# A fused attention and LSTM kernel: the f16 high part of each GELU made by VectorE instead of a second GELU on ScalarE

## The chip, the cores and the metric

The kernel runs on one core of one Trainium2 chip. The metric is the time of one execution on the device in microseconds. Five engines work beside each other and wait for each other through semaphores: TensorE (PE in the profile; PEld is its weight load), VectorE (DVE), ScalarE (ACT), GpSimd (POOL) and SyncE (SP), which issues the DMAs.

## The reference

For 16 batches of 256 tokens with 256 features: a mixture of experts (one shared expert and two of four routed ones, each a two-layer MLP with a tanh GELU), attention with rotary embedding over 16 heads, a residual, then an LSTM over the tokens and a routed adapter layer.

```python
for e in range(E):
    h = jax.nn.gelu(context_c @ ew1[e] + eb1[e], approximate=True)
    y = h @ ew2[e] + eb2[e]
    out = out + w_be[:, e][:, None, None] * mask[e][None, :, None] * y
shared = jax.nn.gelu(context_c @ sw1 + sb1, approximate=True) @ sw2 + sb2
...
x = x + attention(moe(x, cond))
def step(carry, xw_t):                      # LSTM, one step a token
    a = xw_t + prev_h @ Wh
    ...
x = x + adapter_ffn(lstm(x, cond))
```

All is computed to f32 accuracy: each matmul operand is kept as an f16 high part and an f16 low part (value minus high part), and three products are added (high x high, low x high, high x low).

## The kernel before

The loop is a software pipeline over batches. Pass b does the experts of batch b, the attention of batch b-1 ("early"), the projection and the input product of the LSTM for batch b-2 ("late"), and 16 LSTM steps spread over the pass, whose recurrence runs at its own pace. Passes 0 to 2 are written out, passes 3 to 14 are a loop of six iterations of two passes each, and the passes from 15 to 18 are written out; passes 16 to 18 have no experts. So 16 passes have experts, and passes 2 to 15 have experts with early and late work.

A pass is cut into 48 halves, and the three expert slabs (j = 0 shared, 1 and 2 routed) take 16 halves each: TensorE does layer 1 of a group of two hidden chunks (128 x 256 each) in two halves, four groups a slab, then layer 2 in eight halves. Tables written by hand (PE_AT, ACT_AT, DVE_AT) say at which half each engine does every other piece; each engine's order is fixed by them. An LSTM step comes every third half. On VectorE it has three parts (LA: add the recurrent product, LC: the cell state, LH: the hidden state), and the pieces of the three halves are put in front of LA, between LA and LC, between LC and LH, and behind LH.

What the change touches:
- GE on ScalarE (L941 to L952). Layer 1 of a group stands in one of two PSUM banks. For each of the two chunks ScalarE evaluates the GELU twice from PSUM: into `sq` (f32, two buffers) and into `hh[:, 0]` (f16, the high part). Four activations a group; behind the fourth, `s_vs` is raised. It frees the bank for TensorE (L644) and starts HL. In front of the first, ScalarE waits for layer 1 (`s_l1`), for the subtraction of two groups ago (`s_hs`, it frees `sq`) and for layer 2 of the slab before (`s_l2`, it frees `hh`).
- HL on VectorE (L1213 to L1219): `hh[:, 1] = sq - hh[:, 0]`, one 128 x 512 operation a group, 12 a pass. It stands four halves behind the start of its group in the table.
- TensorE's layer 2 waits for HL (L660).

Other lines that the rows name: L673 and L675 are the QKV product, L1263 to L1282 the rotary embedding on VectorE, L714 the transposes that wait for it; L729 and L1289 the scores and their row maxima; L749, L999 and L764 scores, exponentials and the product with V; L829 and L834 the recurrent product of an LSTM step, L1353 and L1355 LA, L1034 and L1038 its tanh on ScalarE, L1366 the new state; L1235 and L1237 split a 128 x 512 f32 tile into high and low part, once a pass; L817 is the LSTM's input product and L1027 its copy.

Of the kernel before, what the change touches and what calls it, by code (L numbers as in the profile page):

```python
# [18 lines left out]
ALU = mybir.AluOpType  # L19
ACT = mybir.ActivationFunctionType  # L20
# [19 lines left out]
def match(flat, like):  # L40

    return flat if len(like.shape) == 2 else flat.rearrange("p (a n) -> p a n", a=like.shape[1])


def wait(engine, sem, value):

    if not (isinstance(value, int) and value <= 0):
        engine.wait_ge(sem, value)


def mixer_kernel(nc, d):
    B, T, D = 16, 256, 256
# [28 lines left out]
    with ExitStack() as ctx:  # L81
        def sb(name, shape, dt=F32):
            return ctx.enter_context(nc.sbuf_tensor(name, shape, dt))

        def sem(name):
            return ctx.enter_context(nc.semaphore(name))

        banks = [ctx.enter_context(nc.psum_tensor(f"bank{i}", [P, 512], F32)) for i in range(8)]
        l1_bank = banks[0:2]
# [29 lines left out]
        sq = sb("sq", [P, 2, 2 * T])  # L119
        hh = sb("hh", [P, 2, HC, T], F16)  # L120
# [62 lines left out]
        def stage(i):  # L183
            src = chunks[i][0]
            n = 1
            for s in src.shape[1:]:
                n *= s
            flat = raw_w[:, (i % 2) * W:(i % 2) * W + n]
            return flat
# [10 lines left out]
        def columns(i, ap, part):  # L200
            return ap if i not in LSTM_CHUNKS else ap.rearrange("p (c n) -> p c n", c=KC)[:, :, part]
# [59 lines left out]
        s_l1 = sem("s_l1")  # L261
        s_vs = sem("s_vs")
        s_hs = sem("s_hs")
        s_l2 = sem("s_l2")
        s_y = sem("s_y")
        s_acc = sem("s_acc")
# [63 lines left out]
        for j in range(3):  # L330
            for g in range(GROUPS):
                at = 2 * HC * j + 2 * g
                for m in range(2):
                    pieces = [("GE", j, g, 2 * m), ("GE", j, g, 2 * m + 1)]
                    ops = ACT_AT.setdefault(at + 2 + m, [])
                    ops[:] = ops + pieces if ops[0:1] == [("OEL",)] else pieces + ops
                DVE_AT.setdefault(at + 4, []).insert(0, ("HL", j, g))
# [579 lines left out]
        def _(act):  # L917
            A = nc.scalar.activation
            UN = 1.0 / WSCALE
            for i in range(NCH):  # L920
                _, hi, _, _, scale = chunks[i]
# [3 lines left out]
                for part, more in column_parts(i):  # L925
                    ins = A(columns(i, hi, part), columns(i, match(stage(i), hi), part), ACT.Copy, scale=scale * more)
# [10 lines left out]
            def moe(step, b):  # L937
                kind, j = step[0:2]
                blk = wshared[:] if j == 0 else wsel[:, j - 1, :]
                bias = blk[:, 4 * W:].bitcast(F32)  # L940
                if kind == "GE":  # L941
                    g, m, f16 = step[2], step[3] // 2, step[3] % 2
                    n = 12 * b + 4 * j + g
                    if step[3] == 0:
                        act.wait_ge(s_l1, n + 1)
                        wait(act, s_hs, n - 1)
                        wait(act, s_l2, 3 * b + j)
                    dst = hh[:, 0, 2 * g + m, :] if f16 else sq[:, g % 2, m * T:(m + 1) * T]
                    ins = A(dst, l1_bank[g % 2][:, m * T:(m + 1) * T], ACT.Gelu_apprx_tanh,  # L949
                            bias=bias[:, 2 * g + m:2 * g + m + 1], scale=UN)  # L950
                    if step[3] == 3:
                        ins.then_inc(s_vs, 1)  # L952
                else:
                    if j == 2:
                        b = b - 1
                    u = 3 * b + j
                    act.wait_ge(s_l2, u + 1)
                    if j == 0:
                        wait(act, s_cs, b)
                    else:  # L960
                        wait(act, s_acc, 2 * b + j - 1)
                        if j == 2 and not (isinstance(b, int) and b < 3):
                            act.wait_ge(s_rd, 16 * (b - 1))
                    for m in range(KC):
                        ins = A((acc if j == 0 else yb)[:, m, :], y_bank[:, m * T:(m + 1) * T], ACT.Identity,
                                bias=bias[:, HC + m:HC + m + 1], scale=UN)
                    ins.then_inc(s_y, 1)
# [79 lines left out]
            def emit(b, par, on):  # L1047

                def do(x):
                    if x[0] in ("GE", "YE"):  # L1050
                        moe(x, b)
                    elif x[0] in ("XE", "RE"):
                        lstm(x, b, par)
                    else:
                        att(x, b)

                for seg in range(LT):
                    step = lstm_step(seg, on)
                    first, mid, last = [at_half(ACT_AT, SPAN * seg + i, on) for i in range(SPAN)]
                    for x in first:  # L1060
                        do(x)
                    if step:
                        lstm(("LG",) + step, b, par)
                    for x in mid[:1]:
                        do(x)
                    if step:
                        lstm(("LU",) + step, b, par)
                    for x in mid[1:] + last:
                        do(x)
# [17 lines left out]
        def _(dve):  # L1087
            V = nc.vector
# [51 lines left out]
            for i in range(max(NCH, B)):  # L1140
# [4 lines left out]
                if i < B:  # L1145
                    dve.wait_ge(s_gx[i % 2], 16 * (i // 2 + 1))
                    for n, (lo, hi) in enumerate(SEGS):
                        ins = V.tensor_reduce(sums[:, n, :, i:i + 1], (xt, xr)[i % 2][:, :, lo:hi], AX.X, ALU.add)
# [53 lines left out]
            for n in range(8):  # L1202
                ins = V.tensor_scalar(table[:, :, n], ident[0:B, 0:B], row[:, n:n + 1], None, ALU.mult)
# [7 lines left out]
            def moe(step, b):  # L1211
                kind = step[0]
                if kind == "HL":  # L1213
                    j, g = step[1:]
                    n = 12 * b + 4 * j + g
                    hi, lo = (hh[:, k, 2 * g:2 * g + 2, :] for k in range(2))
                    dve.wait_ge(s_vs, n + 1)
                    V.tensor_tensor(lo, sq[:, g % 2, :].rearrange("p (m t) -> p m t", m=2), hi, ALU.subtract  # L1218
                                    ).then_inc(s_hs, 1)  # L1219
                elif kind == "AC":  # L1220
                    j = step[1]
                    if j == 2:
                        b = b - 1
                    dve.wait_ge(s_y, 3 * b + j + 1)
                    wait(dve, s_acc, 2 * b + j - 1)
                    for n, (lo, hi) in enumerate(SEGS):
                        w = gates_b[:, bass.ds(b, 1), 3 * (j - 1) + n]
                        ins = V.scalar_tensor_tensor(acc[:, :, lo:hi], yb[:, :, lo:hi], w, acc[:, :, lo:hi],
                                                     ALU.mult, ALU.add)
                    ins.then_inc(s_acc, 1)  # L1230
                elif kind == "CA":
                    a = b - 1
                    dve.wait_ge(s_acc, 2 * a + 2)
                    wait(dve, s_qkv, 3 * a)
                    V.tensor_copy(cs[:, 0], acc[:]).then_inc(s_ch, 1)  # L1235
                    dve.wait_ge(s_ch, a + 1)
                    V.tensor_tensor(cs[:, 1], acc[:], cs[:, 0], ALU.subtract).then_inc(s_cs, 1)  # L1237
                elif step[1] == 0:
                    dve.wait_ge(s_xt, 16 * b + 32)
                    dve.wait_ge(s_l1, 12 * b + 12)  # L1240
                    V.tensor_copy(xs[:, 0], xt[:]).then_inc(s_xc, 1)
                else:
                    dve.wait_ge(s_xc, b + 2)
                    V.tensor_tensor(xs[:, 1], xt[:], xs[:, 0], ALU.subtract).then_inc(s_xs, 1)
# [298 lines left out]
```

## Time and profile before

| what | value |
|---|---|
| median of 3 runs | 1699.83 us (1696.27 to 1702.05) |
| the profiled execution, its own time | 1699.41 us |
| its span (first to last instruction) | 1697.8 us |
| busy: PE, PEld | 1299.7 us (77%), 959.3 us (57%) |
| busy: DVE, ACT | 1038.4 us (61%), 917.2 us (54%) |
| chain that ended last | PE 42%, DVE 22%, issue 10%, ACT 10% |
| granted TensorE clock, mean | 0.929 of full speed |

Busy time is the sum over an engine's instructions; the chain follows the last instruction back through what released each step. The granted clock is given as a share of 2.4 GHz; 0.50 is 1.2 GHz. No engine is busy all the time, so the waits decide, and these are read in a loop iteration.

### The profile page before, as it was taken

To read this page: it belongs to the slowest core of one execution; us is meant where nothing else is said; L and a number is where in the kernel's file an instruction comes from. 1 tells how busy PE (TensorE), PEld (TensorE's weight loads), DVE (VectorE), ACT (ScalarE), POOL (GpSimd) and SP (SyncE) were. 2 spreads that over 40 slices of the span, in tenths; PEclk is the share of its full clock that TensorE was granted. 3 is DMA by queue.
4 is the path that set the end of the run, shared out by engine and by line. 5 is a ranking of instruction groups with operands and counts; after the bars stand their busy time and mean duration, and the time that the engine had idled before them with its cause. 6 is when DMAs were issued, how large, how long until landed. Compare 5 with 4: busy or idle time off the path is not lost.

```text
span 1697.8 us, 46309 instructions
## 1 busy us (share of the span) xinstructions
PE 1299.7 (77%) x17856; PEld 959.3 (57%) x17856; DVE 1038.4 (61%) x3178; ACT 917.2 (54%) x2130; POOL 9.2 (1%) x18
## 2 busy tenths in 40 slices
PE   0106989888878887989798987898788888775447
PEld 0004757666657665757566655666566666543434
DVE  5453555666756765767576766676576767654554
ACT  2123777666656665666566665666566666432211
POOL 1000000000000000000000000000000000000000
PEclk9999999999989999999999999999999999865655
DMA  5784222212111212222221222121212120001024
GB/s 169 254 269 162 106 75 101 77 58 76 58 27 58 75 53 72 64 70 64 72 64 70 64 71 65 58 76 58 77 58 76 64 64 15 14 24 41 8 69 135
DMA packets 114428, 132.94 MB, mean 78 GB/s; under 512 B 76788, under 2 KB 100998, under 8 KB 109320
## 3 DMA queue, kind: packets, MB, share of 16 engines
q1 hardware_dynamic: 114184, 129.69, 24.1%
q8 instruction: 153, 2.51, 0.6%
q14 instruction: 91, 0.75, 0.1%
HBM read 107.11 MB, written 22.57 MB: 76 GB/s over the span
## 4 chain that ended last, share of the span: by engine, by line
PE 42%; DVE 22%; issue 10%; ACT 10%; DVEq 1%; SPq 0%; ACTq 0%; DMA 0%
PE bank L649 7%; PE bank L663 6%; PE bank L817 5%; PE bank L829 4%; PE bank L834 4%; PE bank L764 3%; DVE mneg L1289 3%; DVE hh L1218 2%; PE bank L673 2%; PE bank L714 2%; DVE pre L1353 2%; DVE pre L1355 2%; ACT probs L999 2%; DVE prod L1359 2%; PE bank L793 2%
## 5 line engine op out<-in xcount | busy, mean ns | idle before, releaser
L1034 ACT ACTIVATE gates<-pre 128x128 f32<-128x128 f32 x256 | 80.3, 314 | 269.1 <-DVE pre L1355 267.6
L649 PE MATMUL bank<-xs,wsel 128*128 128x256 f16 x1536 | 203.3, 273 | 7.4 <-ACT hh L949 7.4
L829 PE MATMUL bank<-hs,lstm_w 128*128 128x16 f16 x4096 | 143.8, 171 | 84.8 <-DVE hs L1366 51.9
L663 PE MATMUL bank<-hh,wsel 128*128 128x256 f16 x1536 | 206.3, 278 | 0.0
L829 PEld LDWEIGHTS bank<-hs,lstm_w 128*128 128x128 f16 x4096 | 132.9, 97 | 117.1 <-DVE hs L1366 68.5
L1289 DVE TENSOR_REDUCE mneg<-bank 128x2 f32<-128x512 f32 x256 | 168.6, 686 | 45.8 <-PE bank L729 45.8
L1353 DVE TENSOR_TENSOR pre<-bank,xw 128x128 f32<-128x128 f32 x256 | 74.1, 290 | 195.1 <-PE bank L834 192.2
L1218 DVE TENSOR_TENSOR hh<-sq,hh 128x512 f16<-128x512 f32 x192 | 132.1, 688 | 86.2 <-ACT hh L949 86.2
L999 ACT ACTIVATE probs<-bank 128x512 f32<-128x512 f32 x256 | 140.5, 592 | 66.0 <-PE bank L764 54.1
L663 PEld LDWEIGHTS bank<-hh,wsel 128*128 128x128 f16 x1536 | 138.9, 99 | 38.6 <-issue 22.6
L649 PEld LDWEIGHTS bank<-xs,wsel 128*128 128x128 f16 x1536 | 134.9, 97 | 42.9 <-issue 17.2
L834 PE MATMUL bank<-hs,lstm_w 128*128 128x32 f16 x4096 | 142.8, 178 | 0.0
L949 ACT ACTIVATE sq<-bank,wsel 128x256 f32<-128x256 f32 x256 | 121.3, 474 | 28.7 <-PE bank L649 28.2
L1038 ACT ACTIVATE tanc<-gates 128x32 f32<-128x32 f32 x256 | 58.3, 228 | 118.2 <-DVE gates L1362 118.2
L834 PEld LDWEIGHTS bank<-hs,lstm_w 128*128 128x128 f16 x4096 | 121.7, 97 | 0.0
L949 ACT ACTIVATE hh<-bank,wsel 128x256 f16<-128x256 f32 x256 | 121.1, 473 | 0.0
L649 PE MATMUL bank<-xs,wshared 128*128 128x256 f16 x768 | 107.7, 289 | 10.9 <-ACT hh L949 10.3
L1366 DVE SCALAR_TENSOR_TENSOR hs<-gates,tanc 128x32 f16<-128x32 f32 x256 | 48.4, 189 | 99.5 <-ACT tanc L1038 99.5
L817 PE MATMUL bank<-x,lstm_w 128*128 128x256 f16 x768 | 99.0, 281 | 3.7 <-DVE x L1328 3.7
L663 PE MATMUL bank<-hh,wshared 128*128 128x256 f16 x768 | 98.3, 273 | 0.0
L764 PE MATMUL bank<-probs,vp 128*32 128x256 f32 x1024 | 73.2, 406 | 25.5 <-ACT probs L999 25.5
L649 PEld LDWEIGHTS bank<-xs,wshared 128*128 128x128 f16 x768 | 71.8, 102 | 35.9 <-ACT hh L949 14.7
(192 smaller groups left out, 2047.6 us busy)
## 6 DMA issues: line engine op xcount, KB each, us to landing
wsel<-expert_blocks SPq DMA_DIRECT2D x32, 2053.0 KB, 8.0
hist<-in_ew SPq DMA_DIRECT2D x8, 1024.0 KB, 7.3
expert_blocks<-wsel SPq DMA_DIRECT2D x4, 2048.0 KB, 14.0
xt<-in_xT SPq DMA_DIRECT2D x24, 256.0 KB, 2.7
xr<-in_xL SPq DMA_DIRECT2D x16, 256.0 KB, 2.8
mixed<-an SPq DMA_DIRECT2D x16, 256.0 KB, 2.1
an<-mixed SPq DMA_DIRECT2D x256, 16.0 KB, 1.9
resid<-yb SPq DMA_DIRECT2D x16, 256.0 KB, 2.3
```

Of the source, the lines that this page charges most:

```text
L649: ins = mm(bank[:, second * T:(second + 1) * T], w1[wp][:, c, ch * P:(ch + 1) * P], xs[:, xp, c, :], start=(second == 0 and k == 0 and c = ...
L663: ins = mm(y_bank[:, m * T:(m + 1) * T], w2[wp][:, ch, m * P:(m + 1) * P], hh[:, hp, ch, :], start=(ch == 0 and k == 0 and m == 0), stop=( ...
L764: ins = mm(bD[32 * j:32 * j + 32, (q % 2) * T:(q % 2 + 1) * T], vp[:, k, 4 * q + j, :], probs[:, (4 * q + j) % RING, k, :], start=(k == 0) ...
L817: ins = mm(bank[:, m * T:(m + 1) * T], wl[0][wp][:, cc, g * P:(g + 1) * P], x2[:, par, xp, cc, :], start=(m == 0 and n == 0 and cc == 0), ...
L829: mm(hb[:, g, 0:B], wl[1][1][:, cc, g * P:(g + 1) * P], last[:, 0, cc, prev, :], start=(g == 0 and cc == 0), stop=False, skip_group_check= ...
L834: ins = mm(hb[:, g, :].rearrange("p (n b) -> p n b", n=2), wl[1][0][:, cc, g * P:(g + 1) * P], last[:, :, cc, prev, :], start=False, stop= ...
L949: ins = A(dst, l1_bank[g % 2][:, m * T:(m + 1) * T], ACT.Gelu_apprx_tanh, bias=bias[:, 2 * g + m:2 * g + m + 1], scale=UN)
L999: A(probs[:, h % RING, :, :], (bA, bB, bC)[h % 3][:].rearrange("p (k q) -> p k q", k=KC), ACT.Exp).then_inc(s_exp, 1)
L1034: A(gates[:, 0:GC], pre[:], ACT.Tanh, scale=UN / 2).then_inc(s_sig, 1)
L1218: V.tensor_tensor(lo, sq[:, g % 2, :].rearrange("p (m t) -> p m t", m=2), hi, ALU.subtract).then_inc(s_hs, 1)
L1289: V.tensor_reduce(mneg[:, :, h:h + 1], (bA, bB)[h % 2][:].rearrange("p (t k) -> p t k", t=TT), AX.X, ALU.max, negate=True).then_inc(s_mx, 1)
L1353: V.tensor_tensor(pre[:], hb[:, :, 0:B], xw[:, xp, :, s, :], ALU.add).then_inc(s_pa, 1)
```

## The change

ScalarE evaluates each GELU once, into `sq`. VectorE then makes the high part itself, by copying `sq` to `hh[:, 0]` (f32 to f16), and subtracts as before. The subtraction waits for the copy through a new semaphore. The wait for layer 2 of the slab before moves from ScalarE to VectorE, in front of the copy.

```diff
@@ ACT_AT
                 for m in range(2):
-                    pieces = [("GE", j, g, 2 * m), ("GE", j, g, 2 * m + 1)]
+                    pieces = [("GE", j, g, m)]
@@ ScalarE, GE
-                    g, m, f16 = step[2], step[3] // 2, step[3] % 2
+                    g, m = step[2:4]
                     n = 12 * b + 4 * j + g
-                    if step[3] == 0:
+                    if m == 0:
                         act.wait_ge(s_l1, n + 1)
                         wait(act, s_hs, n - 1)
-                        wait(act, s_l2, 3 * b + j)
-                    dst = hh[:, 0, 2 * g + m, :] if f16 else sq[:, g % 2, m * T:(m + 1) * T]
-                    ins = A(dst, l1_bank[g % 2][:, m * T:(m + 1) * T], ACT.Gelu_apprx_tanh,
+                    ins = A(sq[:, g % 2, m * T:(m + 1) * T], l1_bank[g % 2][:, m * T:(m + 1) * T], ACT.Gelu_apprx_tanh,
                             bias=bias[:, 2 * g + m:2 * g + m + 1], scale=UN)
-                    if step[3] == 3:
+                    if m == 1:
                         ins.then_inc(s_vs, 1)
@@ VectorE, HL
+                    full = sq[:, g % 2, :].rearrange("p (m t) -> p m t", m=2)
                     dve.wait_ge(s_vs, n + 1)
-                    V.tensor_tensor(lo, sq[:, g % 2, :].rearrange("p (m t) -> p m t", m=2), hi, ALU.subtract
-                                    ).then_inc(s_hs, 1)
+                    wait(dve, s_l2, 3 * b + j)
+                    V.tensor_copy(hi, full).then_inc(s_hc16, 1)
+                    dve.wait_ge(s_hc16, n + 1)
+                    V.tensor_tensor(lo, full, hi, ALU.subtract).then_inc(s_hs, 1)
```

The order of VectorE in the third slab of a loop pass, before: L1218 is the pair's subtraction, L1289 the maxima, L1353 the LSTM's add, L1359 its cell state.

```order
L1218 TENSOR_TENSOR hh<-sq,hh 128x512
L1286 REGISTER_ALU
L1289 TENSOR_REDUCE mneg<-bank 128x2 x2
L1293 REGISTER_ALU
L1297 CAST qkn<-mneg 128x2x8
L1299 TENSOR_TENSOR qkn<-mneg,qkn 128x2x8
L1353 TENSOR_TENSOR pre<-bank,xw 128x128
L1355 TENSOR_TENSOR pre<-pre,bank 128x128
L1217 REGISTER_ALU
L1218 TENSOR_TENSOR hh<-sq,hh 128x512
L1359 SCALAR_TENSOR_TENSOR prod<-gates 128x64
L1362 SCALAR_TENSOR_TENSOR gates<-prod 128x32
```

The same place of VectorE with the change (its lines count on: L1219 is the copy and L1221 the subtraction):

```order
L1219 CAST hh<-sq 128x512
L1221 TENSOR_TENSOR hh<-sq,hh 128x512
L1288 REGISTER_ALU
L1291 TENSOR_REDUCE mneg<-bank 128x2 x2
L1295 REGISTER_ALU
L1299 CAST qkn<-mneg 128x2x8
L1301 TENSOR_TENSOR qkn<-mneg,qkn 128x2x8
L1355 TENSOR_TENSOR pre<-bank,xw 128x128
L1357 TENSOR_TENSOR pre<-pre,bank 128x128
L1217 REGISTER_ALU
L1219 CAST hh<-sq 128x512
L1221 TENSOR_TENSOR hh<-sq,hh 128x512
```

Nothing else moved: one copy stands in front of each subtraction, the first ahead of two maxima, the second between the two parts of an LSTM step.

The order of ScalarE at the start of the second slab, before: L1034 and L1038 are the LSTM's tanh, L949 the GELUs, L1027 a copy of the LSTM's input product.

```order
L949 ACTIVATE sq<-bank,wsel 128x256
L949 ACTIVATE hh<-bank,wsel 128x256
L1032 REGISTER_ALU
L1034 ACTIVATE gates<-pre 128x128
L949 ACTIVATE sq<-bank,wsel 128x256
L1038 ACTIVATE tanc<-gates 128x32
L949 ACTIVATE hh<-bank,wsel 128x256
L945 REGISTER_ALU
L949 ACTIVATE sq<-bank,wsel 128x256
L949 ACTIVATE hh<-bank,wsel 128x256
```

The same place of ScalarE with the change:

```order
L948 ACTIVATE sq<-bank,wsel 128x256
L1031 REGISTER_ALU
L1033 ACTIVATE gates<-pre 128x128
L948 ACTIVATE sq<-bank,wsel 128x256
L1037 ACTIVATE tanc<-gates 128x32
L946 REGISTER_ALU
L948 ACTIVATE sq<-bank,wsel 128x256 x2
L1026 ACTIVATE xw<-bank,lbias 128x256 x2
```

The second half of the first group's second chunk used to stand behind the tanh of L1038; with the change the group ends in front of it.

## Rows read from the trace of the kernel before

**Rows 1.** Windows, one loop iteration: stretch, length, busy (count) of each engine, clock, DMA.
```profile
845.90:1023.30 177.40, 150.93 (x2200) 113.53 (x2200) 116.40 (x366) 110.20 (x262) 0.00 (x0) 0.98 0.21 65
```

**Rows 2.** Waits of that iteration: who waited, for what: us, times, longest.
```profile
PE bank L829 <- issue: 6.5, 2, 3.7
...
PE bank L729 <- DVE mneg L1289: 5.4, 6, 1.0
...
PE bank L714 <- DVE qkn L1282: 3.9, 2, 2.0
...
PE bank L749 <- ACT probs L999: 3.6, 4, 1.4
...
PE bank L649 <- ACT hh L949: 2.3, 4, 0.7
```

**Rows 3.** Groups of instructions, whole run: shapes, count, busy us, mean ns, idle before.
```profile
L949 ACT ACTIVATE hh<-bank,wsel 128x256 f16<-128x256 f32 x256 | 121.1, 473 | 0.0
...
L949 ACT ACTIVATE hh<-bank,wshared 128x256 f16<-128x256 f32 x128 | 60.4, 472 | 0.0
...
L1235 DVE CAST cs<-acc 128x512 f16<-128x512 f32 x16 | 6.8, 427 | 0.1
```

**Rows 4.** Timeline, VectorE: start, us, engine, line, operation, [idle before <- releaser].
```profile
936.40 0.43 DVE L1235 CAST cs<-acc 128x512 f16<-128x512 f32 x1
...
936.86 0.69 DVE L1237 TENSOR_TENSOR cs<-acc,cs 128x512 f16<-128x512 f32 x1
...
950.22 0.43 DVE L1275 CAST qkn<-t 128x512 f16<-128x512 f32 x1
950.56 0.28 DVE L1353 TENSOR_TENSOR pre<-bank,xw 128x128 f32<-128x128 f32 x1
```

**Rows 5.** Timeline, first slab of the second pass of that iteration.
```profile
938.33 0.47 ACT L949 ACTIVATE sq<-bank,wshared 128x256 f32<-128x256 f32 x1
938.68 0.48 ACT L949 ACTIVATE hh<-bank,wshared 128x256 f16<-128x256 f32 x1
...
939.22 0.83 PE L649 MATMUL bank<-xs,wshared 128*128 128x256 f16 x6 [0.66 <-ACT hh L949]
...
944.98 0.29 DVE L1353 TENSOR_TENSOR pre<-bank,xw 128x128 f32<-128x128 f32 x1 [0.48 <-PE bank L834]
...
952.86 1.07 PE L714 MATMUL bank<-ident,qkn 128*128 128x128 f16 x16 [1.89 <-DVE qkn L1282]
```

**Rows 6.** Timeline, second slab of the same pass.
```profile
967.81 0.46 ACT L949 ACTIVATE hh<-bank,wsel 128x256 f16<-128x256 f32 x1
...
968.32 0.83 PE L649 MATMUL bank<-xs,wsel 128*128 128x256 f16 x6 [0.52 <-ACT hh L949]
...
982.63 0.40 PE L749 MATMUL bank<-qT,kT 50*128 50x256 f16 x4 [0.37 <-ACT probs L999]
```

**Rows 7.** Timeline, third slab of the same pass.
```profile
1002.17 0.69 DVE L1218 TENSOR_TENSOR hh<-sq,hh 128x512 f16<-128x512 f32 x1
...
1004.97 0.68 DVE L1218 TENSOR_TENSOR hh<-sq,hh 128x512 f16<-128x512 f32 x1
...
1006.55 0.56 PE L829 MATMUL bank<-hs,lstm_w 128*128 128x16 f16 x16 [0.38 <-DVE hs L1366]
...
1007.40 0.69 DVE L1218 TENSOR_TENSOR hh<-sq,hh 128x512 f16<-128x512 f32 x1 [0.51 <-ACT hh L949]
...
1010.92 0.39 PE L749 MATMUL bank<-qT,kT 50*128 50x256 f16 x4 [1.44 <-ACT probs L999]
```

**Rows 8.** Timeline and windows at two stretches with a lowered clock.
```profile
1474.80 3.45 PE L714 MATMUL bank<-ident,qkn 128*128 128x128 f16 x32 [3.08 <-DVE qkn L1282]
...
1474.80:1476.50 1.70, 1.70 (x17) 1.70 (x18) 0.76 (x5) 0.80 (x2) 0.00 (x0) 0.50 0.26 30
...
363.36 1.07 PE L764 MATMUL bank<-probs,vp 128*32 128x256 f32 x16 [1.71 <-ACT probs L999]
...
365.20:368.60 3.40, 3.40 (x24) 1.86 (x21) 1.48 (x7) 1.04 (x4) 0.00 (x0) 0.50 0.02 5
```

More of the change, by code:

```diff
@@ L263, in mixer_kernel @@
         s_hs = sem("s_hs")
+        s_hc16 = sem("s_hc16")
         s_l2 = sem("s_l2")
```

## The prediction, made before the changed kernel ran

> **What bounds the kernel now.** I read the busy time of one loop iteration first. An iteration is two passes (two batches further on) and takes 177.4 us, in which TensorE is busy for 150.93, VectorE for 116.40 and ScalarE for 110.20 [rows 1]. TensorE is nearest to being the bound, so the change can act only through TensorE's 26 us of waiting. The list of waits of that iteration names them: 6.5 us at the loop's edge ("issue", no engine waited for), 5.4 for the row maxima and 3.9 for the rotary result, both made by VectorE, 3.6 for ScalarE's exponentials, and only 2.3 for ScalarE's GELUs (four waits, two a pass) [rows 2]. The reader is to see there that the GELUs, which the change halves, are a small cause, and that VectorE, which gets more work, holds TensorE up longer. I then followed a pass in the timeline and noted at each TensorE wait what ended it, and what stood on VectorE just before that.
>
> **What is removed.** The f16 GELU: 256 + 128 = 384 activations of 0.47 us, 181.5 us of ScalarE [rows 3]. They are issued 0.35 us apart (938.33, 938.68 [rows 5]), so a group of two lets the bank go 0.72 us earlier. ScalarE is busy for 62% of an iteration, and this pays only where TensorE waits for it. There are two such places in a pass. After the table load TensorE waits 0.66 us for the fourth GELU [rows 5]; two GELUs are done 0.72 us earlier, so the wait goes. In the second slab it waits 0.52 us for the activation at 967.81 [rows 6]; that one is gone, and the piece left ahead of it is done in time. The exponentials are no third place: the 0.37 us wait at 982.63 [rows 6] is behind a table load that follows a copy of TensorE's own result, so I count nothing.
>
> **What is added.** One rounding for each of the 192 GELU pairs, on VectorE, ahead of the subtraction. The same operation in the same shape is in the trace 16 times: 0.43 us each [rows 3]. What counts is from its start to the start of the subtraction that needs it: 936.40 to 936.86, 0.46 us [rows 4], 12 x 0.46 = 5.5 us a pass, 192 x 0.46 = 88 us in all. The bounds by the nearest rows are 0.34 us (a cast and an add that does not wait for it, 950.22 to 950.56 [rows 4]) and 0.69 (no faster than the subtraction [rows 4]); I take 0.46, the row with the same tiles, type and wait. Above it, an operation that waits less could start sooner: that can't make the pair shorter than before. The moved wait for layer 2 of the slab before costs nothing: that layer ends at half 15, 31 or 47, and the first pair of the next slab stands four halves or more behind it. The new wait for the rounding is within the 0.46. Behind both stand VectorE's recurrence, maxima and rotary work, for which TensorE waits.
>
> The Trainium skill, "VectorE: DVE Perf Modes", section "The DRAIN you can't avoid", holds that a semaphore between chained VectorE instructions costs nothing extra. By that rule the pair would grow by 0.34; the rows above have 0.46 with the wait and 0.34 without one, so this trace does not agree. It is rival two.
>
> **The walk through a pass**, in shifts against before (a plus is later):
> - First slab. VectorE runs four pairs before the rotary result. The first starts 0.72 us earlier; four roundings add 1.84; a 0.48 us idle at 944.98 takes up some [rows 5]. 1.84 - 0.72 - 0.48 = +0.64 at the transposes of 952.86. TensorE, earlier by 0.66, then waits 1.89 + 0.66 + 0.64 = 3.2 us there instead of 1.89.
> - Second slab. TensorE's wait of 0.52 goes: -0.52. The four pairs here lie in VectorE's slack: in front of the exponentials it used to idle for GELUs and for TensorE.
> - Third slab. The first pair is covered by an idle. The second (1002.17) and third (1004.97) stand in a stretch without a gap, ahead of the state for which TensorE already waits 0.38 us at 1006.55: +0.92. The fourth adds 0.46 but takes up the 0.51 idle at 1007.40, and TensorE's next stop, the 1.44 us for exponentials at 1010.92, hangs on the recurrence through ScalarE [rows 7]. So about 0.1 of the 0.92 is given back: +0.8.
> Sum: 0.64 - 0.52 + 0.8 = +0.92 a pass. Fourteen passes have all of this: 12.9 us. The first two and the tail after the last batch I take as unchanged.
>
> **TensorE's clock.** The 3.2 us wait is new. In the tail a wait of 3.08 us at the same transposes is followed by a granted clock of 0.50, 1.2 GHz, and 32 of them take 3.45 us; in the loop the wait is 1.89 us and 16 take 1.07 [rows 5, 8]. In between it is open: after a 1.71 us wait at 363.36 the clock was 0.50 for the 3.40 us from 365.20 [rows 8], elsewhere such waits pass without it. A stretch like that loses at most half of 3.4, 1.7 us; I count 1.5. The bounds are none and one a pass, 0 and 21 us. I take a little over one in three passes, five: 8 us, because the one wait of this length that the trace has did lower the clock, while TensorE was less busy ahead of that one.
>
> The profiled execution took 1699.4 us, 0.4 under the median of the three runs. 1699.4 + 12.9 + 8 = 1720.3, with the 0.4 some 1721 us.
>
> **The rivals.**
> 1. ScalarE's time decides (faster). If the copies found room everywhere, what is left are the gains: 0.66 + 0.52 a pass, 14 x 1.18 = 16.5 us: 1683 us. For it: VectorE is busy only 66% of the iteration, ScalarE leaves it waiting (0.51 at 1007.40). Against it: the 1.89 and 0.38 us waits end on VectorE. It decides if four copies cost less than the 1.20 us of slack in the first slab and two copies cost nothing in the third.
> 2. The short copy. With 0.34 us: first slab 1.36 - 1.20 = +0.16, second -0.52, third 0.68 - 0.1 = +0.58, a sum of +0.22, 14 x 0.22 = 3 us, and no longer wait to lower the clock: 1703 us. Against it, rows 4.
> 3. The clock falls in every full pass: 12.9 + 21 = 34 us: 1734 us. For it the row at 1474.80, against it that TensorE has dense work on both sides in the loop.
> 4. The copies are hidden nowhere near the critical stretches: six of them on the path (four and two), 2.76 us a pass, with neither gain: 14 x 2.76 = 38.6, with the five slow stretches 47 us: 1746 us. Against it the idle at 944.98 and the earlier start, which hold whatever the copy costs.
>
> **How the numbers follow.** Forecast 57%, rival 1 14%, rival 2 9%, rival 3 11%, rival 4 9%. About 0.3%, 5 us, is what a measurement of this kernel can tell from no change. The forecast's own range is from +5 (a third stretch that gives back half, no clock loss) to +35, 1704 to 1735, and a tenth of it is within 5 us. Slower: 0.51 + 0.11 + 0.09 = 0.71, same: 0.06 + 0.09 = 0.15, faster 0.14. The range of 1695 to 1742 takes in the forecast, rivals 2 and 3, and leaves out rival 1 and the larger part of rival 4, 0.14 + 0.06.
>
> **What would show it.** In the profile after: ScalarE's GELU count halved, near 736 us busy; 192 roundings of 0.43 us with 0.46 to the subtraction; no TensorE wait for the GELU; the wait at the rotary transposes near 3.1 us in place of 1.9; that for the state in the third slab near 1.3 in place of 0.38; more slices with a lowered clock; an iteration of 179 to 181 us. It is wrong if the iteration gets shorter than 177.4, if the rotary wait stays under 2.6 (which the earlier TensorE alone would give), or if the lost time lies at the loop's edge, where I expect the same 6.5 us.

## The result, and the profile after

The changed kernel takes 1736.14 us (median of 4 runs, 1723.40 to 1744.16) against 1698.15 us for the kernel before (4 runs, 1696.27 to 1702.05): a ratio of 1.0223, with a 95% interval of 1.0185 to 1.0260. It is slower by 38 us. The forecast was 1721 us, with a range of 1695 to 1742.

First the top of the page after: busy time of each engine, and the granted clock in 40 slices.

```profile
span 1739.4 us, 46287 instructions
...
PE 1324.0 (76%) x17856; PEld 979.1 (56%) x17856; DVE 1118.0 (64%) x3370; ACT 782.5 (45%) x1746; POOL 9.2 (1%) x18
...
PEclk9999999999989998999899998999899999865656
...
PE 44%; DVE 27%; issue 13%; ACT 9%; DMA 4%; SPq 2%; DVEq 1%; ACTq 0%; POOL 0%; POOLq 0%
```

ScalarE lost its 384 activations (2130 to 1746), VectorE gained its 192 copies (3178 to 3370). The row that the time hangs on is TensorE's: it issues the same 17856 matmuls as before and is busy for 1324.0 us where it was busy for 1299.7. Nothing was added to its work; the 24.3 us are the same matmuls at a lower clock, and ahead of the tail five slices show an 8 where before there was one. The profiled execution took 1740.97 us, 41.6 more than the one before, so by TensorE's account 24.3 of those are clock and 17.3 are waiting.

Most of it lies in the loop and the pass behind it. From the rotary transposes of pass 3 to those of pass 16, thirteen passes, first the kernel before, then the changed one (start:end, length, busy and count of each engine, clock, DMA):

```profile
329.67:1474.80 1145.13, 979.79 (x14235) 734.52 (x14235) 752.24 (x2372) 708.65 (x1685) 0.00 (x0) 0.98 0.20 63
```

```profile
335.65:1519.46 1183.81, 1003.17 (x14235) 751.13 (x14235) 815.23 (x2524) 601.94 (x1381) 0.00 (x0) 0.95 0.20 61
```

These thirteen passes are 38.7 us longer, 23.4 of them in TensorE's busy time. What stands ahead of them is 6.0 us longer and what stands behind them 3.1 us shorter; the prediction took both as unchanged.

The groups of the operations that changed, with the columns of [rows 3]:

```profile
L1221 DVE TENSOR_TENSOR hh<-sq,hh 128x512 f16<-128x512 f32 x192 | 133.0, 692 | 6.6
L948 ACT ACTIVATE sq<-bank,wsel 128x256 f32<-128x256 f32 x256 | 115.3, 468 | 46.0 <-PE bank L650 45.8
...
L1219 DVE CAST hh<-sq 128x512 f16<-128x512 f32 x192 | 81.2, 423 | 35.9 <-ACT sq L948 32.4
```

The copies cost what [rows 3] said, 0.42 us each. They are not where the time is lost. The group of the transposes that wait for the rotary result is nearer to it, first in the kernel before, then after:

```profile
L714 PE MATMUL bank<-ident,qkn 128*128 128x128 f16 x768 | 55.3, 224 | 30.5 <-DVE qkn L1282 29.6 <-DVE qkn L1299 0.9
```

```profile
L715 PE MATMUL bank<-ident,qkn 128*128 128x128 f16 x768 | 69.1, 255 | 53.8 <-DVE qkn L1284 51.0 <-DVE qkn L1301 1.9
```

TensorE is idle ahead of them for 53.8 us instead of 30.5, and the same 768 transposes are busy for 69.1 us instead of 55.3.

One iteration of the loop, as in [rows 1], and what TensorE waits for in it, as in [rows 2]:

```profile
862.20:1045.50 183.30, 154.35 (x2201) 115.92 (x2202) 126.35 (x390) 93.47 (x216) 0.00 (x0) 0.96 0.20 63
```

```profile
PE bank L830 <- issue: 10.0, 3, 3.6
...
PE bank L715 <- DVE qkn L1284: 6.6, 2, 3.3
PE bank L730 <- DVE mneg L1291: 5.4, 6, 1.0
...
PE bank L750 <- ACT probs L998: 4.0, 4, 1.6
...
PE bank L765 <- ACT probs L998: 3.4, 2, 1.7
...
PE bank L830 <- DVE hs L1368: 2.2, 2, 1.1
...
PEld bank L650 <- ACT sq L948: 0.6, 3, 0.2
```

The iteration grew from 177.40 to 183.30 us, more than the 179 to 181 of the prediction. TensorE's busy time in it grew by 154.35 - 150.93 = 3.4, at a granted clock of 0.96 instead of 0.98, and seven such pairs of passes would make the 24 us of the page. The other 2.5 us are waits. The GELUs have nearly left the list (0.6 us on the weight loads is what remains of the 2.3). In their place the wait for the rotary result rose from 3.9 to 6.6, and that for the recurrent state from 0.8 to 2.2. The window begins and ends at a loop edge and so catches three edge stalls; one edge is two of them, 6.5 us, as before.

The transposes of the rotary result in the timeline, in both passes of that iteration, and windows (start:end, length, busy and count of each engine, clock, DMA) behind them:

```profile
888.99 1.89 PE L715 MATMUL bank<-ident,qkn 128*128 128x128 f16 x16 [3.34 <-DVE qkn L1284]
...
891.82 1.06 PE L715 MATMUL bank<-ident,qkn 128*128 128x128 f16 x16
...
976.02 1.07 PE L715 MATMUL bank<-ident,qkn 128*128 128x128 f16 x16 [3.27 <-DVE qkn L1284]
976.93 1.41 PE L664 MATMUL bank<-hh,wshared 128*128 128x256 f16 x6
978.14 1.91 PE L715 MATMUL bank<-ident,qkn 128*128 128x128 f16 x16
```

```profile
888.00:891.00 3.00, 2.01 (x18) 1.95 (x19) 1.30 (x7) 1.17 (x3) 0.00 (x0) 0.54 0.69 133
976.00:979.00 3.00, 2.98 (x31) 2.60 (x32) 0.36 (x3) 1.94 (x2) 0.00 (x0) 0.67 0.96 290
979.00:981.00 2.00, 2.00 (x45) 1.98 (x44) 0.09 (x1) 1.02 (x1) 0.00 (x0) 0.65 1.10 460
```

Sixteen transposes take 1.07 us at 2.4 GHz and 1.89 at 1.2 GHz. In the first pass the clock is already down when they start, after 3.34 us without work; in the second it falls as the first sixteen end, and the sixteen behind them take 1.91. In 12 of the 13 full passes that I followed this way (3 to 15; their waits are 3.17 to 3.54 us) the clock fell at or directly behind these transposes, and the stretch from them to the product with V, where TensorE next waits for exponentials (923.36 in this pass), took 34.2 to 35.4 us, against 33.1 in the one that was spared. In the kernel before, where the wait is 1.89 to 1.97 us, none of the 13 lost the clock there.

### The profile page after: what moved, and what is told of

Same layout as the page of the kernel before. It is cut to its first block, busy times and chain, and to the rows that moved or that the text cites. A ratio compares the mean times of both kernels' runs of the same rounds, so it can differ in the third digit from the quotient of the medians.

```text
span 1739.4 us, 46287 instructions
## 1 busy us (share of the span) xinstructions
PE 1324.0 (76%) x17856; PEld 979.1 (56%) x17856; DVE 1118.0 (64%) x3370; ACT 782.5 (45%) x1746; POOL 9.2 (1%) x18
## 4 chain that ended last, share of the span: by engine, by line
PE 44%; DVE 27%; issue 13%; ACT 9%; DMA 4%; SPq 2%; DVEq 1%; ACTq 0%; POOL 0%; POOLq 0%
PE bank L650 8%; PE bank L664 8%; PE bank L818 5%; PE bank L830 4%; PE bank L835 4%; PE bank L765 4%; DVE mneg L1291 3%; PE bank L715 3%; DVE hh L1219 2%; DVE pre L1355 2%; ACT probs L998 2%; DVE prod L1361 2%; PE bank L750 2%; PE bank L794 2%; DVE pre L1357 1%
## 5 line engine op out<-in xcount | busy, mean ns | idle before, releaser
L664 PE MATMUL bank<-hh,wsel 128*128 128x256 f16 x1536 | 209.8, 282 | 0.0
L650 PEld LDWEIGHTS bank<-xs,wsel 128*128 128x128 f16 x1536 | 135.8, 98 | 33.2 <-issue 16.7
L1221 DVE TENSOR_TENSOR hh<-sq,hh 128x512 f16<-128x512 f32 x192 | 133.0, 692 | 6.6
L948 ACT ACTIVATE sq<-bank,wsel 128x256 f32<-128x256 f32 x256 | 115.3, 468 | 46.0 <-PE bank L650 45.8
L715 PE MATMUL bank<-ident,qkn 128*128 128x128 f16 x768 | 69.1, 255 | 53.8 <-DVE qkn L1284 51.0
L664 PE MATMUL bank<-hh,wshared 128*128 128x256 f16 x768 | 106.9, 288 | 0.0
L1219 DVE CAST hh<-sq 128x512 f16<-128x512 f32 x192 | 81.2, 423 | 35.9 <-ACT sq L948 32.4
L715 PEld LDWEIGHTS bank<-ident,qkn 128*128 128x128 f16 x768 | 60.2, 117 | 64.4 <-DVE qkn L1284 55.3
```

What stands on the lines that cost most here:

```text
L650: ins = mm(bank[:, second * T:(second + 1) * T], w1[wp][:, c, ch * P:(ch + 1) * P], xs[:, xp, c, :], start=(second == 0 and k == 0 and c = ...
L664: ins = mm(y_bank[:, m * T:(m + 1) * T], w2[wp][:, ch, m * P:(m + 1) * P], hh[:, hp, ch, :], start=(ch == 0 and k == 0 and m == 0), stop=( ...
L715: ins = nc.tensor.transpose(out[:, g, tt * P:(tt + 1) * P], qkn[:, tt, h0:h0 + 2, :].rearrange("p h s -> p (h s)"), ident16[:])
L948: ins = A(sq[:, g % 2, m * T:(m + 1) * T], l1_bank[g % 2][:, m * T:(m + 1) * T], ACT.Gelu_apprx_tanh, bias=bias[:, 2 * g + m:2 * g + m + 1 ...
L1219: V.tensor_copy(hi, full).then_inc(s_hc16, 1)
L1221: V.tensor_tensor(lo, full, hi, ALU.subtract).then_inc(s_hs, 1)
```

## The experiments

The theory at this point: the walk of the prediction is right in kind (VectorE's copies delay the rotary result and the state by about 1 us a pass, 15 us in all), and the rest, over 20 us, is TensorE's clock, which falls because the wait at the rotary transposes grew from 1.9 to 3.3 us. The rivals: the copies alone cost all of it in plain waiting; or it is the order of the instructions and not the length of the wait.

**Only the GELU part.** The changed kernel without the copy and its wait; the high part's rounding is left out, and the high part is set to zero once at the start.

```diff
-                    V.tensor_copy(hi, full).then_inc(s_hc16, 1)
-                    dve.wait_ge(s_hc16, n + 1)
```

> The removal alone: ScalarE evaluates each GELU once, VectorE subtracts as before and makes no high part (that rounding is left out, layer 2 gets zeros for it). Theory A (the loss is the copies on VectorE plus a TensorE clock that falls behind the longer rotary wait): both GELU waits of a pass go (0.66 + 0.52 us), VectorE gets nothing, the rotary wait stays near 1.9 us and no more stretches with a lowered clock appear: 1698 - 14 x 1.18 = 1682 us, 1678 to 1690. Theory B (removing GELUs disturbs the pass by itself, for example by losing a helpful alignment at the loop's edge): no faster than 1695 us, and more stretches at half clock than before.

Measured: 1677.47 us, a ratio of 0.9891 (0.9866 to 0.9915). With ScalarE's work halved and nothing added, the kernel is 19 us faster, a little more than expected. The gain in the prediction is real: a pass that keeps its clock is 1.1 us shorter (33.3, 24.1 and 26.2 us instead of 33.6, 24.5 and 26.6: from the rotary transposes to the product with V, from there to the wait for exponentials in the third slab, and from there to the next transposes; I use these three stretches below as well). That the whole comes near rival 1's sum, 14 x 1.18 = 16.5 us, is partly chance: of the 23.2 us between the two profiled spans 13.0 lie in the thirteen passes, the others ahead of them and behind them. The later iterations hold a surprise: one of them in the middle is no shorter than before.

```profile
829.40:1007.00 177.60, 152.99 (x2200) 115.42 (x2200) 116.73 (x366) 93.61 (x215) 0.00 (x0) 0.96 0.21 65
...
829.50:850.00 20.50, 17.39 (x201) 11.90 (x202) 12.71 (x41) 7.67 (x20) 0.00 (x0) 0.83 0.10 21
...
938.08 1.07 PE L715 MATMUL bank<-ident,qkn 128*128 128x128 f16 x16 [2.25 <-DVE qkn L1282]
...
939.00:943.00 4.00, 4.00 (x61) 3.69 (x59) 0.36 (x2) 2.69 (x3) 0.00 (x0) 0.57 1.02 328
```

TensorE is busy for 2.1 us more than in [rows 1] with the same 2200 matmuls. The 20 us behind the loop's edge, with a clock of 0.83, are no part of that, for the kernel before has the same there:

```profile
842.90:863.40 20.50, 17.07 (x198) 11.57 (x199) 12.40 (x41) 9.18 (x24) 0.00 (x0) 0.83 0.10 21
```

What is new is the second pass of the iteration. There the rotary wait is 2.25 us where it was 1.89, and the clock fell behind it (0.57 from 939.00). The first pass is 1.1 us shorter (83.7 us for 84.8 from transposes to transposes), the second 1.1 longer (93.8 for 92.7). In the whole run six of the 13 passes have a rotary wait of 2.24 to 2.26 us, and four of them lost the clock directly behind it; of the seven with 1.89 to 1.97 none did. So the gain is in part given back to the clock at these transposes, without any copy.

**Only the copy.** The kernel before, both GELUs kept, with a copy into a spare tile ahead of each subtraction, which waits for it. In this kernel and the next a tile of the setup (`cbrow`) lies in `acc` instead of in room of its own.

```diff
+                    V.tensor_copy(spare[:], sq[:, g % 2, :].rearrange("p (m t) -> p m t", m=2)).then_inc(s_hc16, 1)
+                    dve.wait_ge(s_hc16, n + 1)
```

> The addition alone: ScalarE as before with both GELUs, VectorE copies each pair to a spare f16 tile and subtracts behind it. Theory A: first slab 4 x 0.46 - 0.48 = +1.36, third slab +0.85, no gains, 2.2 us a pass, 31 us; the rotary wait is 1.89 + 1.36 = 3.25 us, as long as with the full change, so the clock falls in nearly every pass again, 14 x 1.5 = 21 us more: about 1750 us, 1740 to 1760. Theory C (the clock has no part, the copies simply cost more on the path): 1698 + 31 = 1729 us and a rotary wait without half-clock transposes behind it.

Measured: 1765.45 us, a ratio of 1.0417 (1.0388 to 1.0446), 69 us. The two parts add up within 12 us: -19 + 69 = +50, against the measured 38. TensorE is busy for 1326.9 us in the profiled execution, 27 more than before: this part, too, loses a good part of its time through the clock. It is above the 1740 to 1760 expected. In passes that keep their clock the three stretches are 33.6, 25.8 and 28.0 us, 2.7 us a pass more than in the kernel before and not 2.2; 14 x 2.7 = 38 and the 27 of the clock are 65 of the 69.

This run also limits what may be said of the wait. At the rotary transposes TensorE waits 3.17 to 3.44 us, much as in the changed kernel, but the clock fell at or directly behind them in 8 of the 13 passes and not in 12. One that kept it, and the clock in the 4 us from there:

```profile
805.94 1.07 PE L716 MATMUL bank<-ident,qkn 128*128 128x128 f16 x16 [3.23 <-DVE qkn L1286]
...
805.94:809.94 4.00, 4.00 (x77) 3.86 (x78) 0.86 (x5) 2.86 (x3) 0.00 (x0) 1.00 0.98 333
```

**Is it the copy or the wait for it?** The same copy, but the subtraction doesn't wait for it; the wait for the copy's semaphore stands ahead of the next group's copy instead.

> As the addition alone (e2: VectorE copies each pair to a spare tile), but the subtraction does not wait for the copy. If the row of before holds, the start of the copy and that of the subtraction are 0.34 us apart in place of 0.46, 12 x 0.12 = 1.4 us a pass less VectorE work, of which six copies stand in critical stretches: 14 x 0.7 = 10 us less than e2, about 1755 us. By the rule that a semaphore between chained VectorE instructions costs nothing (the Trainium skill, VectorE: DVE Perf Modes) the two kernels take the same time, 1765 us, and the distance is the same in both.

Measured: 1742.32 us, a ratio of 1.0277 (1.0258 to 1.0295). The timeline of both on VectorE, first the kernel whose subtraction waits, then the one whose subtraction doesn't:

```profile
736.08 0.42 DVE L1220 CAST spare<-sq 128x512 f16<-128x512 f32 x1
736.54 0.69 DVE L1222 TENSOR_TENSOR hh<-sq,hh 128x512 f16<-128x512 f32 x1
```

```profile
1009.00 0.43 DVE L1221 CAST spare<-sq 128x512 f16<-128x512 f32 x1
1009.34 0.68 DVE L1222 TENSOR_TENSOR hh<-sq,hh 128x512 f16<-128x512 f32 x1
```

From start to start it is 0.46 us with the wait and 0.34 without, so the wait costs 0.12 us, 192 times (the 192 pairs of either kernel lie between 0.45 and 0.47, and between 0.33 and 0.34). The kernel takes 23 us less without it, where 10 were expected. That 192 x 0.12 is 23 as well is chance, since not every copy stands where TensorE waits. The two pairs of [rows 4] differed in their second operation too; here only the place of the wait is different. The Trainium skill, "VectorE: DVE Perf Modes", section "The DRAIN you can't avoid", says that in a chain of eight copies such a semaphore cost nothing extra. These two runs, a copy and a subtraction, don't agree. TensorE's busy time says where that goes: it is 1315.2 us here and 1326.9 with the wait, so of the 18.3 us between the two profiled executions 11.7 are clock again. The rotary wait of this kernel is 2.66 to 2.94 us, and in only 2 of the 13 passes was the clock lowered directly behind it.

**Is it the idle time of TensorE?** The changed kernel with 12 matmuls of 256 columns put ahead of the rotary wait in each full pass; their result is used by nobody.

```diff
+                    if kind == "TQ" and on[0] and late:
+                        pe.wait_ge(s_an, 2 * c + 2)
+                        for _ in range(12):
+                            mm(bD[:, 0:T], qkv_w[:, 0, 0:P], xs[:, 0, 0, :], start=True, stop=True,
+                               skip_group_check=True)
```

> The changed kernel, with 12 matmuls of 128x256 (1.3 us at full clock, result overwritten unread) that TensorE runs just ahead of the wait for the rotary result, from pass 2 on. They fit into the 3.2 to 3.5 us wait, so they take no time of their own. Theory A: the idle is near 2.0 us, the clock falls as rarely there as before, and about 20 us come back: 1698 + 14 x 1.09 = 1713 us, 1708 to 1720; mean clock back near 0.93. Theory C (no part of the clock): the same time as the changed kernel, about 1736 us. If the matmuls delay the path, slower than 1740.

Measured: 1716.21 us, 1.0110 (1.0072 to 1.0148), 20 us faster than the changed kernel and near to what the clock theory wanted. But the passes did not say so: the wait was down to 1.95 and 2.22 us, and the stretch behind the transposes still lost the clock in 7 of 13 passes (the expectation of the next run says 5). Only a part of the 20 us could be the clock. The trace had another part: at the loop's edge one stall where there had been two.

```profile
855.06 0.56 PE L835 MATMUL bank<-hs,lstm_w 128*128 128x16 f16 x16 [3.49 <-issue]
```

In the changed kernel it is two, and in the one before as well [rows 2]:

```profile
1045.47 0.27 PE L830 MATMUL bank<-hs,lstm_w 128*128 128x16 f16 x4 [3.59 <-issue]
...
1048.72 0.47 PE L830 MATMUL bank<-hs,lstm_w 128*128 128x16 f16 x12 [2.97 <-issue]
```

The fillers had removed about 3 us at each edge, by being there and not by being busy. Four runs take this apart: more filler in the changed kernel, filler in the kernel before, and in both the same number of instructions with 4 columns instead of 256, which take part in the edge but fill little of the wait.

**Changed kernel, 24 fillers of 256 columns.**

> The changed kernel with 24 filler matmuls of 128x256 (2.6 us) ahead of the wait for the rotary result in place of e3's 12, so that TensorE idles 0.6 to 1.0 us there and not 2. They are hidden still. Theory A (the loss beyond the walk of 1.09 us a pass is the clock): with less idle the clock falls more rarely behind these transposes than in e3 (5 of 13 there), 1705 to 1716 us, at best 1698 + 15 = 1713 or a little under. Theory D (the clock falls for the 1.6 and 1.7 us waits at the exponentials as well, so filling one wait alone can't bring it back): no better than e3, 1716 us.

Measured: 1704.01 us (10 runs), 1.0047 (1.0029 to 1.0066), a little under the range of the first theory.

**Kernel before, 12 fillers of 256 columns.**

> Control: the kernel before with the 12 filler matmuls (1.3 us) inside its rotary wait of 1.89 to 1.97 us. If they are hidden and add nothing of their own, the same time as before, 1697 us within 4. If they delay the transposes, up to 1.3 us a pass: 1715 us. If they keep the clock up where it fell before, up to 6 us faster.

Measured: 1685.38 us, 0.9946 (0.9929 to 0.9964), 10 us faster than the kernel before, where I had expected no change. This is a miss, and the next but one run shows that it is the edge: matmuls that compute nothing made the kernel faster. One stall is left of two:

```profile
838.05 0.57 PE L834 MATMUL bank<-hs,lstm_w 128*128 128x16 f16 x16 [3.73 <-issue]
```

**Changed kernel, 24 fillers of 4 columns.** The 256 columns of the first filler, above, are cut to 4.

```diff
-                            mm(bD[:, 0:T], qkv_w[:, 0, 0:P], xs[:, 0, 0, :], start=True, stop=True,
+                            mm(bD[:, 0:4], qkv_w[:, 0, 0:P], xs[:, 0, 0, 0:4], start=True, stop=True,
```

> The changed kernel with 24 filler matmuls of only 4 columns at the place of e6: the same number of instructions in the loop, but TensorE stays idle about 2.5 to 3 us there. In e3, e6 and e7 one of the two fetch stalls at the loop's edge (2.8 of 6.5 us, 6 edges) was gone, so they mixed two effects. Theory E (the edge alone): as e6, 1704 us. Theory A (the edge gives about 17 us, the clock the rest): 1736 - 17 = 1719 us, 1712 to 1726, one edge stall of 3.7 us, and transposes at half clock as in the changed kernel. The difference to e6 is then what the idle costs by way of the clock.

Measured: 1718.87 us, 1.0150 (1.0119 to 1.0180).

**Kernel before, 12 fillers of 4 columns.**

> The kernel before with 12 filler matmuls of 4 columns: the same number of instructions as e7, and the rotary wait stays about 1.6 us. The second edge stall should be gone. If nothing else changes, 1696 - 17 = 1679 us; e7 took 1685, so some of the gain is given back. If the idle matters for the clock here as well, slower than e7; if it does not, within 4 us of e7.

Measured: 1687.78 us (9 runs), 0.9948 (0.9930 to 0.9966). The stall that is gone was worth less than expected: the expectations of these runs count six edges and 17 us, the traces show five of about 3 us, 15 us, and the kernel got 8. Where the rest went I did not follow.

Against the kernel before of its own comparison each stands so: changed kernel with wide fillers +8.5 us, with narrow ones +23.2; kernel before with wide fillers -10.1, with narrow ones -7.9. The wide and the narrow version of a pair have the same instructions and the same edge, and differ only in how long TensorE stands still. In the changed kernel that is worth 15 us, in the kernel before 2. The traces show why, first the wide fillers, then the narrow ones, both in the changed kernel:

```profile
956.71 1.07 PE L720 MATMUL bank<-ident,qkn 128*128 128x128 f16 x16 [0.64 <-DVE qkn L1289]
...
956.70:959.00 2.30, 2.29 (x36) 2.23 (x37) 0.35 (x3) 1.64 (x2) 0.00 (x0) 1.00 0.63 143
```

```profile
958.94 1.89 PE L720 MATMUL bank<-ident,qkn 128*128 128x128 f16 x16 [2.69 <-DVE qkn L1289]
...
959.00:961.00 2.00, 2.00 (x18) 1.92 (x19) 0.27 (x2) 0.99 (x2) 0.00 (x0) 0.50 0.69 133
```

With wide fillers the clock stayed at 1.00, and the stretch behind took 33.1 to 33.2 us in all 13 passes. With narrow ones it took 34.3 to 35.6 in 12 of 13. Where they keep the clock, the other two stretches are the same in both (25.4 and 27.3 us). This is the clock term of the rotary wait, apart from everything else. The kernels with wide fillers, compared with each other, give the walk nearly without the clock: 1704.01 - 1685.38 = 18.6 us, in which are also the 12 fillers that one has more.

**A mix.** The single GELU pays where TensorE waits for ScalarE, and the copy costs nothing where VectorE has room. Five of the twelve groups of a pass have both: the first of the first slab and the four of the second. The kernel before with the change for these alone:

```diff
+        ONCE = [(0, 0), (1, 0), (1, 1), (1, 2), (1, 3)]
-                    pieces = [("GE", j, g, 2 * m), ("GE", j, g, 2 * m + 1)]
+                    pieces = [("GE", j, g, 2 * m), ("GE", j, g, 2 * m + 1)][0:1 if (j, g) in ONCE else 2]
...
+                    if (j, g) in ONCE:
+                        wait(dve, s_l2, 3 * b + j)
+                        V.tensor_copy(hi, sq[:, g % 2, :].rearrange("p (m t) -> p m t", m=2)).then_inc(s_hc16, 1)
+                        dve.wait_ge(s_hc16, 5 * b + ONCE.index((j, g)) + 1)
```

> The change for five of twelve groups a pass only: the first group of the shared expert and all four of the second slab are evaluated once and rounded on VectorE, the other seven as before. Theory A: first slab -0.72 + 0.46 - 0.48 = -0.74 at the rotary transposes, second slab -0.52, third slab 0: -1.26 a pass, 14 x 1.26 = 18 us faster than before, 1680 us (1676 to 1690), rotary wait near 1.8 us and no new half-clock stretches. Theory B (fewer GELUs disturb the pass by itself): no faster than 1695.

Measured: 1686.68 us, 0.9943 (0.9922 to 0.9965). The three stretches are 33.0, 24.5 and 25.9 us, the rotary wait 1.89 and 2.15 us: the change without its harm. It is 10 us and not the 18 that I expected; TensorE's busy time, 1306.0 us, is 6 above that of the kernel before, so here too a part went to the clock.

**The mix, with the q transposes one half later.** TensorE does another piece of dense work before it comes to the rotary result.

```diff
-            1: [("PVL",)], 3: [("ON",)], 4: [("QK", 0)], 5: [("QK", 1)], 7: [("V",)], 10: [("TQ", 0)], 11: [("TK",)],
+            1: [("PVL",)], 3: [("ON",)], 4: [("QK", 0)], 5: [("QK", 1)], 7: [("V",)], 11: [("TQ", 0), ("TK",)],
```

> The mixed kernel of e4 (five of twelve groups evaluated once) with TensorE's piece of the q transposes moved from half 10 to half 11, so that the layer-2 matmuls of half 11 (6 matmuls, 0.66 us) run before the rotary wait and not behind it. Theory A: the wait of 1.9 us shrinks by 0.66 and the pass with it, if the scores of pair 0 behind it still find their k transposes copied: 14 x 0.66 = 9 us under e4, 1678 us. Rival: ScalarE's copies of q and k set the start of the scores anyway, so the 0.66 us turns into a wait there: 1687 us as e4.

Measured: 1676.30 us, 0.9889 (0.9866 to 0.9912). The wait is 1.2 to 1.5 us, and the time is within 2 us of the 1678 expected.

**The mix, the later transposes and 12 fillers of 256 columns.**

> e8 (five of twelve groups evaluated once, q transposes at half 11) with 12 filler matmuls of 128x256 ahead of the rotary wait. The second edge stall goes as in e3 and e7: 1676 - 17 = 1659 us at best, 1658 to 1672 us. If the loop's edge only gives back what a longer stretch at low clock takes, as e7 hints, 1666 or more.

Measured: 1656.86 us, 0.9789 (0.9757 to 0.9822). It is the fastest of all, 39 us under the kernel before and 79 us under the changed one. Its first line of the page, and the waits of TensorE between 800 and 1000 us, which hold two loop edges with one stall each:

```profile
PE 1308.3 (79%) x18024; PEld 973.6 (59%) x18024; DVE 1071.2 (65%) x3258; ACT 860.4 (52%) x1970; POOL 9.2 (1%) x18
```

```profile
PE bank L836 <- issue: 6.8, 2, 3.4
...
PE bank L836 <- DVE hs L1378: 1.1, 3, 0.4
...
PE bank L721 <- DVE qkn L1294: 0.2, 1, 0.2
```

The rotary wait is gone (0.2 us). What this kernel still pays is one stall at each edge, mostly 3.4 to 3.7 us, and the maxima and exponentials, which no version touched.

## Why the prediction was right or wrong

**The direction and the range** held: slower by 38 us, 1736 within 1695 to 1742. The likeliest case did not; the result is that of rival 3, the clock that falls in every full pass, which came out at 1734 and had a chance of 11%. It lies 1 us outside the forecast's own range of 1704 to 1735.

**Removed GELUs.** Right. TensorE's waits of 0.66 and 0.52 us for them went, and the GELU part alone gave 19 us for the 16.5 computed, though not all of it in the passes. The 0.37 us wait of the exponentials, which I had left as it was, is still 0.37:

```profile
919.52 0.40 PE L750 MATMUL bank<-qT,kT 50*128 50x256 f16 x4 [0.37 <-ACT probs L998]
```

A side number was wrong: ScalarE came down to 782.5 us and not to 736. The step that failed is the subtraction of 384 x 0.47 us: the removed activations overlapped their neighbours, since they start 0.35 us apart [rows 5], and busy time counts an overlap once. 384 x 0.35 = 134 us, and 917.2 - 782.5 is 134.7.

**Added copies.** Right: 0.42 us each and 0.46 to the subtraction. The copy-only pair showed that of these 0.46 us the wait makes 0.12.

**The walk.** Right in kind, a little short. In passes without a clock loss the three stretches went from 33.6 to 33.1, from 24.5 to 25.4 and from 26.6 to 27.3 us: -0.5, +0.9 and +0.7, where I had -0.52 (second slab), +0.8 (third) and +0.64 (first). The sum is +1.1 a pass and not +0.92, 15 us for 12.9. In the third slab the second and third pair cost their full 0.92, and nothing was given back behind them. Its rows in one pass, with the wait for the state that was 0.38 in [rows 7]:

```profile
1029.71 0.42 DVE L1219 CAST hh<-sq 128x512 f16<-128x512 f32 x1
1030.16 0.69 DVE L1221 TENSOR_TENSOR hh<-sq,hh 128x512 f16<-128x512 f32 x1
...
1031.76 0.56 PE L830 MATMUL bank<-hs,lstm_w 128*128 128x16 f16 x16 [1.11 <-DVE hs L1368]
...
1036.08 0.39 PE L750 MATMUL bank<-qT,kT 50*128 50x256 f16 x4 [1.60 <-ACT probs L998]
```

I had put the state's wait near 1.3 and it is 1.11, and the wait for exponentials, from which I took 0.1 back, rose from 1.44 to 1.60. The wait at the rotary transposes was put at 3.2 and is 3.17 to 3.54.

**The clock.** This is the term that was mis-sized. I counted five stretches of 1.5 us, 8 us; the size of one was right (a pass that loses the clock is 1.1 to 2.3 us longer than one that doesn't), the number was not: 12 of 13 passes. TensorE's busy time rose by 24.3 us. The step that failed is the weighing of one row: I discounted the wait of 3.08 us in the tail [rows 8], as the only one of this length that the trace had, because TensorE was less busy ahead of it. It was the row nearest to the predicted wait, and the dense work on both sides in the loop did not protect the clock. Nor was it the only one: at the loop's edge TensorE stands still for 6.5 us with dense work on both sides, and the kernel before had a clock of 0.83 over the 20 us behind it (842.90 above), at each of its five edges. That row stood in the trace and was read for its length alone.

**The loop's edge.** The stall stayed at 6.5 us, as said.

The sum, from the controls: the walk is 15 to 19 us, and TensorE's idle time at the rotary wait 15. The changed kernel with narrow fillers is at +23; with the 8 us that the fillers give at the edge in the kernel before that makes 31 of the 38. The remaining 7 are not accounted for by an experiment. The shorter wait of the narrow kernel, 2.6 to 3.0 us, is not the reason as far as the traces show, for it lost the clock behind the transposes in 12 of 13 passes too. The profiled executions close without such a rest: of the 38.7 us of the thirteen passes the walk is 13 x 1.1 = 14 and TensorE's longer busy time 23. So the clock costs some 24 us in this execution, and the control gives 15 of them to the rotary wait; the other low stretches stand elsewhere in the pass, and what sets them off was not tried.

**What stays open.** Why two edge stalls become one when the loop has some more matmuls: only 12 and 24 a pass were tried, and neither which number it takes nor whether other instructions would do. And what decides, besides the length of the wait, whether the clock falls: 1.9 to 2.2 us lost it in 7 of 13 passes behind 12 wide fillers and 1.9 to 2.0 in none in the kernel before, 2.6 to 3.0 us lost it in 12 of 13 passes behind narrow fillers, 2.7 to 2.9 in 2 of 13 in the copy without a wait, and 3.2 to 3.4 in 8 of 13 in the copy with one. What comes ahead of the wait differs between these kernels, so the length alone is no rule.

## What to carry to other kernels

Work that moves from one engine to another is paid where the two differ in slack: the same change is a loss of 38 us for all twelve groups of a pass and a gain of 10 for the five in which VectorE has room. When a sum leaves a wait of TensorE longer than any in its neighbourhood, look in the whole trace for the waits of that length, those at a loop's edge too, and price what the clock did after them, once for each pass, before it is discounted. And before an edit that adds instructions is credited with its gain, run it once with the same instructions made small.

## What the runs showed of the hardware

Twelve extra matmuls a pass with 4 columns each, whose result is thrown away, made the kernel before 8 us faster (1687.78 us): TensorE's stall at the loop's edge, in which it waits for no engine, fell from 6.5 to about 3.5 us at five edges. Between a copy and a subtraction on VectorE a semaphore that the second waits for cost 0.12 us (0.46 against 0.34 from start to start). TensorE idle for 3.2 to 3.5 us amid dense work was followed by 1.2 GHz in 12 of 13 passes of one kernel and in 8 of 13 of another, idle for 2.25 us in 4 of 6, and idle for 1.9 to 2.0 us in none of 13 in the kernel before (though 1.9 to 2.2 us behind fillers in 7 of 13); matmuls that compute nothing, put into such a wait, gave 15 us against the same number of narrow ones.
